# Joined edits at the start, in the plan, in the weight loads and at the end of a routed feed-forward kernel, and b2 as three rows of two-byte parts

### What does this kernel compute?

```python
h = x @ W                                    # x normalised per row
e = leaky_relu(s1[:, :, None] + s2[:, None, :], 0.2)   # s1 = h.a1, s2 = h.a2
attention = softmax(where(adj > 0, e, NEG_BIG), axis=-1)
x = x + elu(attention @ h)
xf = layernorm(x).reshape(-1, 128)
topk_logits, topk_idx = top_k(xf @ Wr + br, 2)
gates = softmax(topk_logits, axis=1)
for e in range(64):
    y = relu(xf @ W1[e] + b1[e]) @ W2[e] + b2[e]       # hidden width 256
    out = out + combine[:, e:e + 1] * y
x = x + out
```

### What does the change do?

b2 is loaded once, split on VectorE into three two-byte parts whose sum is exact, sent through DRAM into three partitions, and added by a third product into the same PSUM bank as the two products with W2; VectorE then only copies the result out. The joined changes are: W is centred by a product with a centring matrix, in place of a mean, a subtraction and a transpose; the loads of x, the pads and the weights have another order, and TensorE's first groups start ahead of the router's bias and b1; the statistics of x run further ahead; the plan takes fewer steps, some of them at the middle of the first stage; the gates are computed before the loop; TensorE runs products whose results are not used at the start and in the gap between the stages; ScalarE scales the second result of each row in the last stage.

```diff
-FILLS = 7 + 2 * NH
+FILLS = 6 + 2 * NH
 AHEAD_1 = 6
 BR_STEPS = 4
-PLAN_TILES, PLAN_ROWS = 14, 29
+PLAN_TILES, PLAN_ROWS = 4, 9
+GAP_WARM = (8, 20, 26)
 W_PARTS = 8
-X_TILES = (0, 4, 12, NT)
+W1_AT, W2_AT, PADS_B_AT = (1, 3, 6, 8, 11, 13), (2, 5, 7, 10, 12, 15), MID
+X_TILES = (0, 4, 12, 28, NT)
+X_EARLY = (2, 2, 3, 3, 2)
+WARM = (6, 2, 3, 6)
 UN = 8
+COPY_TURNS = 3
 TURNS = TILES // UN
 AHEAD = 3
...
+    b2_parts = nc.dram_tensor("b2_parts", [3, NE, D], BF16, kind="Internal").ap()
...
+        b2_rows = scratch[0:3, 0:NE * D // 2].bitcast(BF16).rearrange("p (e d) -> p e d", e=NE)
+        b2_f = w2[0:NE, NE - 1, 0, :]
+        b2_hi = w2[0:NE, NE - 1, 1, 0:D // 2].bitcast(BF16)
+        b2_mid = w2[0:NE, NE - 1, 1, D // 2:D].bitcast(BF16)
+        b2_lo = w2[0:NE, NE - 2, 1, D // 2:D].bitcast(BF16)
...
-            for q, (first, last) in enumerate(zip(X_TILES, X_TILES[1:])):
+            def load_x(q):
+                first, last = X_TILES[q:q + 2]
                 sp.dma_start(x_all[:, first:last, :], x_v[:, first:last, :]).then_inc(x_in[q], 16)
 
...
+            load_x(0)
+            load_x(1)
+            with nc.allow_non_contiguous_dma(reason="256 words of a vector, laid on the partitions"):
+                sp.dma_start(a_sb[:, :], a.rearrange("(t f) o -> f (t o)", t=2)).then_inc(a_in, 16)
+            sp.dma_start(wr_sb, Wr).then_inc(route_in, 16)
+            sp.dma_start(br_sb, br.rearrange("(o e) -> o e", o=1)).then_inc(route_in, 16)
+            sp.dma_start(b1_sb, b1).then_inc(b1_in, 16)
+            sp.dma_start(b2_f, b2).then_inc(b2_in, 16)
+            sp.wait_ge(adj_in, 16 * GT)
+            load_x(2)
+            load_x(3)
+            sp.wait_ge(fill_done, FILLS)
+            sp.wait_ge(x_in[-1], 16)
+            load_pads(pads_a)
+            sp.wait_ge(b2_split, 4)
+            for part_of, rows_of in enumerate((b2_hi, b2_mid, b2_lo)):
+                sp.dma_start(b2_parts[part_of], rows_of).then_inc(b2_out, 16)
...
-            b2_flat = b2.rearrange("e d -> (e d)")
-
-            def load_b2(start, stop):
-                sp.dma_start(b2b[:, start:stop], b2_flat[start:stop].partition_broadcast(P)).then_inc(b2_in, 16)
+
...
             sp.wait_ge(o_done, NG)
-            load_b2(0, b2_mid)
             sp.wait_ge(lg_done, NG)
             sp.wait_ge(x1_done, NG)
-            sp.wait_ge(counted, 2)
-            sp.wait_ge(dest_done, NG)
-            sp.wait_ge(gate_sub, 1)
-            load_b2(b2_mid, NE * D)
+            sp.dma_start(b2_rows, b2_parts).then_inc(b2_rows_in, 16)
             for i in range(NR):
                 sp.wait_ge(scattered[i], GT * TOPK * 16 * NG // NR)
 
-            sp.wait_ge(table, 2)
+            sp.wait_ge(table_r, 1)
             sp.wait_ge(copied, 16 * NE)
 
...
+            copy_xT(0)
...
+            act.wait_ge(gates, 1)
+            per = NT // CHUNKS
+            for c in range(CHUNKS):
+                act.wait_ge(ys_in[c], 16)
+                for t in range(c * per, (c + 1) * per):
+                    ins = nc.scalar.activation(res_v[:, t, 1, :], res_v[:, t, 1, :], ACT.Copy,
+                                               scale=gate[:, 1, t:t + 1])
+                ins.then_inc(second_done, 1)
...
-            dve.wait_ge(wm_ps, 1)
-            nc.vector.tensor_tensor(w_sb[:, 0:D], w_sb[:, 0:D], ps_wm, ALU.subtract).then_inc(wc_done, 1)
             head_stats(0)
-            dve.wait_ge(wT_ps, 1)
+            dve.wait_ge(w_ps, 1)
             nc.vector.tensor_copy(wT, ps_wT).then_inc(wT_sb, 1)
+            nc.vector.tensor_copy(w_sb[:, 0:D], ps_wm).then_inc(w_done, 1)
             head_mom(0)
             dve.wait_ge(wa_ps, 1)
             nc.vector.tensor_scalar(w_sb[:, D:D + 1], ps_wa[:, 0:1], 1 - ALPHA, None, ALU.mult).then_inc(wa_done, 1)
             nc.vector.tensor_scalar(w_sb[:, D + 1:HE], ps_wa[:, 1:2], ALPHA, None, ALU.mult).then_inc(wa_done, 1)
-            head_rstd(0)
             dve.wait_ge(adj_in, 16 * GT)
             nc.vector.tensor_scalar(edge, adj_sb, 0.0, -1.0, ALU.is_gt, ALU.add).then_inc(mask_pre, 1)
+            head_rstd(0)
             dve.wait_ge(mask_pre, 1)
             nc.vector.tensor_scalar(mask.rearrange("p i (b n) -> p (i b) n", b=2), edge, -NEG_BIG, None, ALU.mult)\
                 .then_inc(mask_done, 1)
...
-            dve.wait_ge(b1_ps, 1)
-            nc.vector.tensor_copy(w1b[:, :, HID:WB].rearrange("p e c -> p c e"),
-                                  ps_b1.rearrange("p (c e) -> p c e", c=HC)).then_inc(b1_done, 1)
-            dve.wait_ge(mask_done, 1)
-
...
+                dve.wait_ge(b2_in, 16)
+                nc.vector.tensor_copy(b2_hi, b2_f).then_inc(b2_split, 1)
+                dve.wait_ge(b2_split, 1)
+                nc.vector.tensor_tensor(b2_f, b2_f, b2_hi, ALU.subtract).then_inc(b2_split, 1)
+                dve.wait_ge(b2_split, 2)
+                nc.vector.tensor_copy(b2_mid, b2_f).then_inc(b2_split, 1)
+                dve.wait_ge(b2_split, 3)
+                nc.vector.tensor_tensor(b2_lo, b2_f, b2_mid, ALU.subtract).then_inc(b2_split, 1)
...
+            def ends_of(half):
+                return nc.vector.scalar_tensor_tensor(
+                    out=diag, in0=ps_rank[0:NE, 0, :], scalar=1.0, in1=ident[0:NE, 0:NE],
+                    op0=ALU.mult, op1=ALU.mult, accum_out=end_col[:, half:half + 1])
...
+            step(ends_of(1))
+            step(nc.vector.tensor_tensor(late_i[:, :], end_col[:, 1:2], late_more[:, :], ALU.add))
             step(nc.vector.tensor_scalar(late_i[:, :], late_i[:, :], 7, None, ALU.logical_shift_right))
+            nc.vector.tensor_tensor(ntb[:, :], full_i[:, :], late_i[:, :], ALU.add).then_inc(plan, 1)
...
+            made[0] += 2
+            dve.wait_ge(plan, made[0])
             dve.wait_ge(tin_ps, 1)
+            step(nc.vector.tensor_tensor(edges[:, :], bank[0][0:NE, 256:257].to_broadcast([NE, 3]), back[:, :],
+                                         ALU.subtract))
...
+            dve.wait_ge(gate_exp, 1)
+            nc.vector.tensor_scalar(gate[:, 0, :], gate[:, 1, :], 1.0, None, ALU.add).then_inc(gate_add, 1)
             dve.wait_ge(table_ps, 1)
             nc.vector.tensor_scalar(tile_r[:, :], bank[1][0:1, 256:256 + TILES], float(P), None, ALU.mult)\
+                .then_inc(table_r, 1)
+            nc.vector.tensor_copy(tile_e[:, :], bank[1][0:1, 0:TILES]).then_inc(table_e, 1)
+            dve.wait_ge(gate_add, 1)
+            nc.vector.reciprocal(gate[:, 0, :], gate[:, 0, :]).then_inc(gate_rec, 1)
+            dve.wait_ge(gate_rec, 1)
+            nc.vector.tensor_tensor(gate[:, 1, :], gate[:, 0, :], gate[:, 1, :], ALU.mult).then_inc(gates, 1)
+            dve.wait_ge(table_e, 1)
...
-            dve.wait_ge(gate_exp, 1)
...
-            dve.wait_ge(b2_in, 16 * 2)
...
-                    nc.vector.tensor_tensor(yout[k % NB], f_y[k % NB],
-                                            b2b[:, bass.ds(e[k] * D, D)], ALU.add).then_inc(y_done[k % NB], 1)
+                    nc.vector.tensor_copy(yout[k % NB], f_y[k % NB]).then_inc(y_done[k % NB], 1)
 
             turns(dve, turn)
 
 
-            res = w1b[:, :, :].rearrange("p e w -> p (e w)")
             dve.wait_ge(gates, 1)
             per = NT // CHUNKS
             for c in range(CHUNKS):
                 dve.wait_ge(ys_in[c], 16)
                 for t in range(c * per, (c + 1) * per):
                     nc.vector.scalar_tensor_tensor(
-                        out=x_all[:, t, :], in0=res[:, TOPK * t * D:(TOPK * t + 1) * D], scalar=gate[:, 0, t:t + 1],
+                        out=x_all[:, t, :], in0=res_v[:, t, 0, :], scalar=gate[:, 0, t:t + 1],
                         in1=x_all[:, t, :], op0=ALU.mult, op1=ALU.add).then_inc(sum1_done, 1)
-                for t in range(c * per, (c + 1) * per):
-                    dve.wait_ge(sum1_done, t + 1)
-                    nc.vector.scalar_tensor_tensor(
-                        out=x_all[:, t, :], in0=res[:, (TOPK * t + 1) * D:(TOPK * t + 2) * D],
-                        scalar=gate[:, 1, t:t + 1], in1=x_all[:, t, :],
-                        op0=ALU.mult, op1=ALU.add).then_inc(sum_done, 1)
+                dve.wait_ge(sum1_done, (c + 1) * per)
+                dve.wait_ge(second_done, c + 1)
+                t = slice(c * per, (c + 1) * per)
+                nc.vector.tensor_tensor(x_all[:, t, :], x_all[:, t, :], res_v[:, t, 1, :], ALU.add)\
+                    .then_inc(sum_done, 1)
...
+            def keep_warm(products):
+                for _ in range(products):
+                    mm(bank[4][:, 0:2 * P], before[:, :], ident[:, :].bitcast(BF16), start=True, stop=True)
+
+            pe.wait_ge(consts, 3)
+            keep_warm(WARM[0])
+            pe.wait_ge(w_in, 16)
+            mm(ps_wT, w_sb[:, 0:D], centre, start=True, stop=True)
+            mm(ps_wm, centre, w_sb[:, 0:D], start=True, stop=True).then_inc(w_ps, 1)
             turn_x(0)
-            pe.wait_ge(w_in, 32)
-            pe.wait_ge(fill_done, 1)
```

(181 more changed lines are left out.)

212 lines of the change are left out of this document (74 added, 138 removed).

### Where does the old version spend its time?

One profiled execution on the slowest core, in us unless ns is written; L12 is line 12 of the kernel. 1 busy time (PEld: TensorE's weight loads), 2 busy tenths in 40 slices (PEclk: granted clock), 3 DMA queues, 4 the chain that ended last, 5 costly groups with the idle time before them and its releaser, 6 DMA issues.

```text
span 520.7 us, 14108 instructions
## 1 busy us (share of the span) xinstructions
PE 390.0 (75%) x3154; PEld 349.6 (67%) x3155; DVE 403.9 (78%) x2146; ACT 270.2 (52%) x838; POOL 320.5 (62%) x343
## 2 busy tenths in 40 slices
PE   2789999998999964297888889888877888791000
PEld 1688888887888842187887788788777888781000
DVE  3469999999999985477776777677677777770897
ACT  1398888888888930054454454444444454450000
POOL 1005777777777777147777777777677777774000
PEclk9999999999999975599999999999999999996555
DMA  8999999991344438533333333333333332222997
GB/s 240 271 226 250 270 337 344 338 332 54 101 125 107 121 106 269 184 82 92 91 109 94 89 96 93 95 90 97 87 91 85 89 98 58 46 48 58 350 347 212
DMA packets 102710, 81.64 MB, mean 157 GB/s; under 512 B 11338, under 2 KB 95515, under 8 KB 102419
## 3 DMA queue, kind: packets, MB, share of 16 engines
q1 hardware_dynamic: 91248, 63.72, 47.3%
q0 software_dynamic: 10240, 17.09, 10.1%
q10 hardware_dynamic: 1186, 0.43, 0.4%
HBM read 51.28 MB, written 38.40 MB: 172 GB/s over the span
## 4 chain that ended last, share of the span: by engine, by line
DVE 35%; issue 23%; DMA 14%; POOL 12%; DVEq 7%; PE 4%; ACT 2%; POOLq 1%; ACTq 1%; SPq 0%
DMA expert_results<-tok,dest 10%; POOL late_rows L411 7%; DVEq L255 5%; POOL expert_results L419 4%; DVE x_all L916 3%; DVE x_all L921 3%; DVE b2b L628 3%; DVE b2b L641 2%; DVE b2b L709 2%; DVE stats L654 2%; DVE wide L869 2%; DVE tok L904 2%; DVE stats_x L622 2%; DVE b2b L727 2%; DMA b2b<-L_ffn_br 2%
## 5 line engine op out<-in xcount | busy, mean ns | idle before, releaser
L419 POOL DMA_INDIRECT expert_results<-tok,dest x192 | 189.6, 987 | 75.7 <-issue 58.6
L1078 PE MATMUL bank<-wide 128*128 128x128 f32 x768 | 124.7, 285 | 28.6 <-DVE wide L869 28.2
L1078 PEld LDWEIGHTS bank<-wide 128*128 128x128 f32 x768 | 102.0, 193 | 36.0 <-DVE wide L869 34.6
L1096 PE MATMUL bank<-w,wide 128*128 x768 | 120.5, 280 | 5.0 <-issue 4.5
L1096 PEld LDWEIGHTS bank<-w,wide 128*128 128x128 f32 x768 | 101.2, 192 | 10.4 <-issue 10.2
L549 ACT ACTIVATE wide<-bank,rden 128x128 f32<-128x128 f32 x192 | 60.0, 363 | 85.2 <-PE bank L1078 79.3
L411 POOL DMA_INDIRECT early_rows<-tok,dest x64 | 65.2, 1018 | 59.4 <-DVE dest L733 40.2
L549 ACT ACTIVATE wide<-bank,negmax 128x128 f32<-128x128 f32 x192 | 59.9, 363 | 60.1 <-PE bank L1078 60.1
L904 DVE TENSOR_TENSOR tok<-bank,b2b 128x128 f32<-128x128 f32 x192 | 55.3, 288 | 30.4 <-DMA expert_results<-tok,dest 27.9
L411 POOL DMA_INDIRECT late_rows<-tok,dest x64 | 63.7, 996 | 20.4 <-issue 17.4
L861 DVE COPY wide<-bank 128x128 f32<-128x128 f32 x192 | 54.9, 286 | 12.4 <-PE bank L1071 5.7
(11 more groups left out here) (165 smaller groups left out, 678.8 us busy)
## 6 DMA issues: line engine op xcount, KB each, us to landing
tok<-late_rows SPq DMA_DIRECT2D x130, 66.0 KB
w1b<-L_ffn_W SPq DMA_DIRECT2D x8, 1024.0 KB
w<-L_ffn_W SPq DMA_DIRECT2D x16, 512.0 KB
w1b<-expert_results SPq DMA_DIRECT2D x8, 1024.0 KB, 11.9
early_rows<-b2b SPq DMA_DIRECT2D x1, 4224.0 KB, 36.1
late_rows<-b2b SPq DMA_DIRECT2D x1, 4224.0 KB, 43.9
late_rows<-early_rows SPq DMA_DIRECT2D x64, 66.0 KB
out<-x_all SPq DMA_DIRECT2D x8, 512.0 KB, 5.9
```

What stands on the lines that cost most here:

```text
L419: pool.indirect_dma_start(out=ys, out_offset=bass.IndirectOffsetOnAxis(ap=ydest[k], axis=0), in_=yout[k % NB], in_offset=None, bounds_chec ...
L1078: ins = mm(f_h[q][:, c, :], wbuf[q][:, c * P:(c + 1) * P], xT[q], start=True, stop=True)
L1096: ins = mm(f_y[k % NB], hT[k % 2][:, c, :], w2[:, bass.ds(e[k], 1), c, :], start=(c == 0), stop=(c == HC - 1))
```

### How long did it take before?

| what | value |
|---|---|
| time, median of 3 runs | 524.59 us (522.74 to 525.07) |
| the profiled execution's own time | 522.9 us |
| span of the profiled execution | 520.7 us |
| busy, share of the span | PE 75%, DVE 78%, ACT 52%, POOL 62% |
| granted TensorE clock, mean | 0.921 of full speed |
| granted TensorE clock from 205 to 232 us | 0.65 |
| load of the second part of b2, issued in the gap | 2,291 KB, 10.1 us to landing |
| the first group's projection on TensorE starts | 14.43 us |
| GpSimd's last row scatter ends | about 210 us |
| last 40 us: results read back and sums stored | 8 chunks of 1,024 KB in, 8 of 512 KB out; 349 GB/s in most slices |

### Faster or slower?

Change in run time: +1.3%.

The kernel after took 530.29 us (median of 4 runs, 529.98 to 531.83), the kernel before, beside it, 523.93 us (4 runs). The ratio is 1.0127, with a 95% interval of 1.0095 to 1.016: it is slower, by 1.3%. The profiled execution's span went from 520.7 to 528.0 us.

A forecast was written before the change was run, and what follows sets the result against it. Four stages, each with its own limit (GpSimd in the loop, data movement at the end), were to give 4 us at the start, 5 in the gap, 0 in the loop and 4 at the end: 13 us, so 511.5 us, between 504 and 519.

The forecast's parts named there:

- the loop: Result scatters, limited by GpSimd at 1.30 us each; TensorE's 1.09 plus 0.12 us a tile still fits, so change of 0.
- The strongest counter-case: Loop: third product lengthens every tile's TensorE chain by 0.12 us, adding 23 us, ending at 534 us; slower had chance 0.06.
- the start: Before the row scatters: TensorE's stream begins without bias and b1, x moves later, W's centring loses a round trip; 4 us gained.
- The end: Last stage: half the scaling goes from VectorE to ScalarE, but 12.6 MB at 350 GB/s bound it; 4 us gained.
- The gap between the last row scatter and the first result scatter: Between the scatter loops: small b2 rows, a shorter plan, moved gates and a busy TensorE give 5 us.
- The 3 us of the landing: After the last scatter: three small rows replace the 2.3 MB b2 load running while its rows land; 3 us gained.
- the 2 us of the rest: Same gap: plan cut from 29 steps to 9, gates moved, TensorE kept busy where its clock fell; 2 us gained.
- VectorE's addition: In the loop: becomes a copy of the same size, off GpSimd's limit; part of the expected 0.

### Why was the prediction wrong?

The forecast of 511.5 us failed in one term, the loop. It took the third product for 0.12 us a tile, from the busy time of a one-partition product of the first stage, added that to TensorE's 1.09 us, found 1.21 us below the 1.30 us that GpSimd needs, and put the loop's change at zero. Measured, the three-row product adds 0.36 us: between starts of the same group TensorE needs 1.00 us a tile with the product left out and 1.36 us with it. That is above the 1.29 us from one of GpSimd's scatters to the next, so TensorE became the limit. With about 0.3 us more once in 8 tiles, where VectorE spends 1.3 us reading the tiles' expert numbers, a turn of 8 tiles took 11.16 us in place of 10.3, and the loop 269.8 us in place of 249.0.

The main cause is thus the third product's shape, three rows among products of 128 rows. With the same rows of b2 padded with zeros to 128 partitions the kernel took 509.8 us, against 530.3 us with three rows, and the loop 250.3 us. With a two-byte product of 128 rows from other data it took 511.7 us, so neither its type nor its address from a register is the cause. With the third product left out it took 507.95 us, so in the 128-row form the product costs about 2 us in all. With the three-row product done twice a tile grew by only another 0.05 us. The weight loads show where the time goes: ahead of the three-row product and behind it they start with their product and not about 0.1 us before it. So the shape as the cause is shown, and why the overlap is lost stays open. The Trainium skill has, on its page TensorEngine Tiling (Array Packing), section Key Properties, that a change of the tiling mode drains TensorE. The lost overlap on both sides agrees with that, but no row here shows the mode, so such a drain is only argued.

The wrong price came from a group of products read as single ones. In the kernel before, three one-row products stand in a row between products of 128 rows (start us, us, engine, line, operation):

```profile
105.59 0.38 PE L934 MATMUL bank<-ident,x_all 128*128 128x128 f32 x2
105.91 0.34 PE L983 MATMUL bank<-b2b 1*128 1x128 bf16 x3
106.18 0.66 PE L986 MATMUL bank<-b2b 128*128 128x64 f32 x4
```

From the start of L934 to the start of L986 it is 0.59 us. Two four-byte products such as those of L934 take about 0.22 us (four take 0.45 us in the loop), which leaves about 0.37 us for the group of three, an estimate. That is what a single three-row product adds in the loop. The forecast divided the group's price by three, but in the loop a second three-row product behind the first adds only 0.05 us, so most of the price is paid once for a group. (The profile puts 0.17 us ahead of the group's weight loads down to a wait for ScalarE, so the first border may be in part such a wait.)

The strongest counter-case was that the product would lengthen the TensorE chain of every tile by its whole 0.12 us, 23 us in all, ending at 534 us. That came close (+20.8 us in the loop, 530.3 us), but by luck: the added time was three times as large, and most of it went into the slack that TensorE had had, 1.29 - 1.00 us a tile. The padded product adds 0.11 us a tile, nearly the forecast's price, and the loop with it took 250.3 us against 249.3 without a third product: at that price it does fit into the slack, as forecast.

Of the other terms, the start gave 3.8 us to the first row scatter, forecast 4, though not by the forecast's sum. With the joined changes alone it gave 6.0 us (36.8 us in place of 42.8), and the kernels that also load and split b2 there had the first row scatter at 38.2 to 39.2 us. The forecast had no term for that; the four VectorE steps of the split take 1.0 us of it, and the rest stays open. By the last row scatter the gain was 6.4 us, since each row scatter also became a little cheaper (1006 and 969 ns on the mean, against 1018 and 996). The end gave 3.9 us, forecast 4: VectorE's 33.6 us of work shrank to 26.7, and the 12.6 MB at about 350 GB/s remained.

The gap between the last row scatter and the first result scatter gave 3.2 us, forecast 5. The 3 us of the landing came: from the start of the last row scatter to SyncE's first step behind it were 5.8 us before and 2.8 after. Of the 2 us of the rest 0.2 came: from SyncE's step to the first tile on TensorE it took 3.0 us in place of 2.8, and from there to the first result scatter 7.2 in place of 7.7, where the chain of waits now runs through the fourth tile's load (3.24 us). After the products that were to keep TensorE busy it was idle for 2.9 us until the first tile's load, and the granted clock, 0.93 from 205 to 213 us, was 0.50 from 213 to 222 us, the same level as for the first tiles before the change (0.51 from 219 to 224 us).

VectorE's addition was rightly called off the limit: with the joined changes alone, which keep the addition, the loop took 250.5 us, and with VectorE's copy and no third product 249.3 us. The joined changes alone took 513.7 us, 10 us below the kernel before. b2 as three rows then cost 16.6 us in the three-row form and gave another 3.9 us in the padded form. In the profiled executions this is 6.2 us less from last row scatter to first result scatter, where the 4 MB load of b2 no longer runs while the last rows and the first tiles land (18.7 us with it, 12.4 in the padded form), and 1.7 us more at the start.

### What carries over to other kernels?

A small product is not priced by its own busy time: compare the starts of the products around it, with and without it, and look whether the weight loads still begin ahead of their products. A bias of a few rows that TensorE adds between full products is better padded with zeros to 128 partitions; here that took 0.25 us from every tile. A price read from a group of like products belongs to the group, until a run shows how it divides. Before giving work to an engine in a balanced loop, ask how much slack it has per tile (here 0.29 us, between 1.00 of TensorE and 1.29 of GpSimd), and by what bound the added work may be wrong.

### What did the runs show of the hardware that was not expected?

- A product over 3 partitions costs more in a stream of 128-partition products than one over 128 partitions: 0.36 us a tile against 0.11 us. Its weight load is about as long, 91 ns for 3x128 and 101 ns for 128x128. This agrees with the Trainium skill (TensorE: Matmul & The Clock Gate, section LDWEIGHTS), where a load's time goes by its columns and not by its rows.
- With a four-byte three-row product in the loop (one run) the granted clock stayed at 0.50 from 230 to 800 us with TensorE busy for 546 of 570 us; with the two-byte one it was 1.00 from 240 to 464 us, with TensorE busy for 219 of 224 us. The two kernels differ in nothing but that product. The one with the four-byte product took 820.9 us, and why its clock stayed low is open.
